# Expert result rows added to the output in DRAM by indirect stores, in place of rows kept, loaded and summed

## The edit

The result rows no longer go to a DRAM tensor of their own. The residual, x_res with the gated h, is stored to `out` first, as soon as it is ready for a batch; then each indirect store adds its 128 rows to the rows of `out` (`compute_op=ALU.add`). The weight of a row is multiplied by tanh of the gate where it is made, and both copies of a token carry the same token number. Two stores that add to the same row must not overlap, so each store waits until the store before it has landed; the first stores of a group also wait for the residual of its batches. The loads of the rows, the sums and the output stores at the end are gone.

```diff
--- before.py
+++ after.py
@@ -258,7 +258,6 @@
         uT_hi = sb(ctx, "upT_hi", [P, 2, EC * P], F32R)
         uT_lo = sb(ctx, "upT_lo", [P, 2, EC * P], F32R)
         Y = sb(ctx, "moe_rows", [P, Y_N, D])
-        YL = sb(ctx, "moe_tokens", [P, 2, 2, NT, D])
 
         bank = [ctx.enter_context(nc.psum_tensor(f"bank{i}", [P, 512], F32)) for i in range(8)]
 
@@ -295,11 +294,11 @@
         cst_in_s, pack_in_s, rope_s = sem("consts_loaded"), sem("pack_loaded"), sem("rope_loaded")
         x_s = [sem(f"x{b}_loaded") for b in range(B)]
         raw_s = [sem(f"raw{g}_loaded") for g in range(4)]
-        out_s, filled_s, fill_s = sem("out_stored"), sem("rows_filled"), sem("fill_ready")
+        filled_s, fill_s = sem("rows_filled"), sem("fill_ready")
+        out_s = [sem(f"out{b}_begun") for b in range(B)]
         sent_s = [sem(f"hn_rows{b}_sent") for b in range(B)]
         ht_s = [sem(f"chunk_rows{n}_loaded") for n in range(HT_SEMS)]
         sc_s = [sem(f"moe_rows{n}_stored") for n in range(Y_N)]
-        yl_s = [sem(f"moe_tokens{n}_loaded") for n in range(2)]
         const_s, hn2_s = sem("constants_made"), sem("hn_copied")
         made_s, s3_mm, s3_s, seen_s, rank_mm, slot_s, tbl_s = (sem(n) for n in
             ("numbers_made", "w3_scale_swapped_mm", "w3_scale_ready", "seen_ready", "rank_done", "slot_ready",
@@ -342,9 +341,9 @@
 
         w2y_s, w2clip_s, w2deq_s = sem("w2_scaled"), sem("w2_clipped"), sem("w2_dequant")
         w2t_s, w2s_s, w2hi_s, w2lo_s = sem("w2T_done"), sem("w2T_scaled"), sem("w2T_hi_ready"), sem("w2T_lo_ready")
-        hTt_s, hThi_s, hTlo_s, gate_s, upmm_s, silu_s, up_s, upT_s, uhi_s, ulo_s, y_mm, y_s, fin_s = (sem(n) for n in
+        hTt_s, hThi_s, hTlo_s, gate_s, upmm_s, silu_s, up_s, upT_s, uhi_s, ulo_s, y_mm, y_s = (sem(n) for n in
             ("tile_hnT_done", "tile_hnT_hi_ready", "tile_hnT_lo_ready", "gate_done", "up_done", "silu_ready",
-             "up_ready", "upT_done", "upT_hi_ready", "upT_lo_ready", "down_done", "moe_row_ready", "final_ready"))
+             "up_ready", "upT_done", "upT_hi_ready", "upT_lo_ready", "down_done", "moe_row_ready"))
 
         def kv_bank(b, t):
             return bank[6] if b else bank[(4, 7, 0, 1)[t]]
@@ -435,7 +434,6 @@
             return bank[(4, 5, 7)[i % 3]]
 
         sorted_rows = nc.dram_tensor("sorted_rows", (SORT_ROWS, ROW), F32, kind="Internal").ap()
-        moe_rows = nc.dram_tensor("moe_out", (2 * B * S, D), F32, kind="Internal").ap()
         FILL_ROWS = Hres[:, :, :].rearrange("p t d -> p (t d)")[:, 0:FILL * ROW].rearrange("p (r c) -> p r c", c=ROW)
 
         block = ctx.enter_context(nc.Block())
@@ -465,8 +463,17 @@
             sp.wait_ge(wt_s, WU_B)
             sp.dma_start(RAW1[:, 0:FT * P], raw3_in).then_inc(raw_s[3], 16)
 
+            def begin_out(b):
+                sp.wait_ge(hx_s, b + 1)
+                sp.dma_start(out[b].rearrange("(t p) d -> p t d", p=P),
+                             X[:, b * NT:(b + 1) * NT, :]).then_inc(out_s[b], 16)
+
+            for b in range(B - 1):
+                begin_out(b)
             for i in range(MT):
                 g = MG[GROUP_OF[i]]
+                if i == HT_N + 2:
+                    begin_out(B - 1)
                 if i == g.tile0:
                     for b in g.batches:
                         sp.wait_ge(sent_s[b], 16 * 2 * NT)
@@ -479,23 +486,8 @@
                 row = sp.value_load(TBL[0:1, 1, i:i + 1], min_val=0, max_val=SORT_ROWS - P)
                 sp.dma_start(HT[:, i % HT_N, :], sorted_rows[bass.ds(row, P), :]).then_inc(ht_s[CHUNK_OF[i][0] % HT_SEMS], 16)
 
-            tokens = moe_rows.rearrange("(k b t p) d -> b p k t d", k=2, b=B, p=P)
-            for b in range(B):
-                last = MG[B_GROUP[b]].tile0 + MG[B_GROUP[b]].tiles
-                for n in range(Y_N):
-                    sp.wait_ge(sc_s[n], 16 * len(range(n, last, Y_N)))
-                if b >= 2:
-                    sp.wait_ge(fin_s, b - 1)
-                for k in range(2):
-                    sp.dma_start(YL[:, b % 2, k, :, :], tokens[b, :, k, :, :]).then_inc(yl_s[b % 2], 16)
-                if b:
-                    sp.wait_ge(fin_s, b)
-                    sp.dma_start(out[b - 1].rearrange("(t p) d -> p t d", p=P),
-                                 X[:, (b - 1) * NT:b * NT, :]).then_inc(out_s, 16)
-            sp.wait_ge(fin_s, B)
-            sp.dma_start(out[B - 1].rearrange("(t p) d -> p t d", p=P),
-                         X[:, (B - 1) * NT:, :]).then_inc(out_s, 16)
-            sp.wait_ge(out_s, 16 * B)
+            for n in range(Y_N):
+                sp.wait_ge(sc_s[n], 16 * len(range(n, MT, Y_N)))
 
 
         @block.tensor
@@ -1244,8 +1236,8 @@
                 own.wait()
                 if b >= 2:
                     dve.wait_ge(sent_s[b - 2], 16 * 2 * NT)
-                dve.tensor_tensor(ZR[:, b % 2, :, :, ROW_W], Lg[:, 6, :, 0:2],
-                                  Lg[:, 9, :, 0:1].to_broadcast([P, NT, 2]), ALU.mult)
+                dve.scalar_tensor_tensor(ZR[:, b % 2, :, :, ROW_W], Lg[:, 6, :, 0:2], tgate[:, 1:2],
+                                         Lg[:, 9, :, 0:1].to_broadcast([P, NT, 2]), ALU.mult, ALU.mult)
                 dve.tensor_copy(ZR[:, b % 2, :, :, ROW_ID].bitcast(I32), IDS[:, b, :, :])
                 iota = cs("iota8").unsqueeze(1).to_broadcast([P, NT, E_])
                 for k in range(2):
@@ -1443,16 +1435,6 @@
                 if n in POST:
                     POST[n](B - 1)
 
-            b = B - 1
-            dve.wait_ge(yl_s[b % 2], 32 * (b // 2 + 1))
-            dve.wait_ge(hx_s, B)
-            dve.wait_ge(fin_s, b)
-            own.step(dve.tensor_tensor(YL[:, b % 2, 0, :, :], YL[:, b % 2, 0, :, :], YL[:, b % 2, 1, :, :], ALU.add))
-            own.wait()
-            xb = X[:, b * NT:(b + 1) * NT, :]
-            dve.scalar_tensor_tensor(xb, YL[:, b % 2, 0, :, :], tgate[:, 1:2], xb, ALU.mult, ALU.add)\
-               .then_inc(fin_s, 1)
-
 
         @block.scalar
         def _(act):
@@ -1716,7 +1698,7 @@
         def _(pool):
             own = Tally(pool, pool_own)
             pool.memset(nhalf[:, :], -0.5).then_inc(nhalf_s, 1)
-            pool.iota(IDS[:, :, :, :], [[S, B], [P, NT], [B * S, 2]], base=0, channel_multiplier=1)
+            pool.iota(IDS[:, :, :, :], [[S, B], [P, NT], [0, 2]], base=0, channel_multiplier=1)
             for g in MG:
                 of = slice(g.tile0, g.tile0 + g.tiles)
                 pool.iota(TILE_I[:, 0, of], [[1, g.tiles]], base=0, channel_multiplier=0).then_inc(made_s, 1)
@@ -1937,21 +1919,14 @@
 
             def store_row(i):
                 pool.wait_ge(y_s, i + 1)
+                for b in MG[GROUP_OF[i]].batches if i == MG[GROUP_OF[i]].tile0 else ():
+                    pool.wait_ge(out_s[b], 16)
+                if i:
+                    pool.wait_ge(sc_s[(i - 1) % Y_N], 16 * ((i - 1) // Y_N + 1))
                 pool.indirect_dma_start(
-                    moe_rows, bass.IndirectOffsetOnAxis(HT[:, i % HT_N, ROW_ID:ROW_ID + 1].bitcast(U32), 0),
-                    Y[:, i % Y_N, :], None, bounds_check=2 * B * S - 1, oob_is_err=False)\
+                    out.rearrange("b s d -> (b s) d"), bass.IndirectOffsetOnAxis(HT[:, i % HT_N, ROW_ID:ROW_ID + 1].bitcast(U32), 0),
+                    Y[:, i % Y_N, :], None, bounds_check=B * S - 1, oob_is_err=False, compute_op=ALU.add)\
                     .then_inc(sc_s[i % Y_N], 16)
-
-            def final(b):
-
-                pool.wait_ge(yl_s[b % 2], 32 * (b // 2 + 1))
-                y, y1 = (YL[:, b % 2, k, :, :].rearrange("p t d -> p (t d)") for k in range(2))
-                xb = X[:, b * NT:(b + 1) * NT, :].rearrange("p t d -> p (t d)")
-                own.step(pool.tensor_tensor(y, y, y1, ALU.add))
-                own.wait()
-                own.step(pool.tensor_scalar(y, y, tgate[:, 1:2], 1.0, ALU.mult, ALU.mult))
-                own.wait()
-                pool.tensor_tensor(xb, xb, y, ALU.add).then_inc(fin_s, 1)
 
             for i in range(MT):
                 if i == 1:
@@ -1959,8 +1934,6 @@
                 if i == 10:
                     send(B - 1)
                 store_row(i)
-                if i >= MT - 8 and (MT - 8 - i) % 2 == 0 and (i - MT + 8) // 2 < B - 1:
-                    final((i - MT + 8) // 2)
 
 
 # ---- launch: one core; the host only lays the arrays out ----
```

## The computation

```python
B, S, D, E, TOPK, FFN = 4, 512, 128, 8, 2, 448
x = x + tanh(g_xattn) * xattn_layer(layernorm(x), ctx)
hs = layernorm(x)
h  = hs + attention(rms(hs, g1)) @ qgroup(w_o).T
hn = rms(h, g2).reshape(T, D)                   # T = B * S = 2048 tokens
tv, ti = top_k(softmax(hn @ w_gate.T), TOPK)    # two experts for each token
rw = scatter(tv / sum(tv))                      # weight of each token and expert
moe = 0
for e in range(E):
    up  = silu(hn @ qgroup(w1[e]).T) * (hn @ qgroup(w3[e]).T)
    moe = moe + rw[:, e:e + 1] * (up @ qgroup(w2[e]).T)
return x + tanh(g_ffn) * (h + moe)
```

## Where the time went without the edit

| | |
|---|---|
| time, median of 3 runs | 652.42 us (650.91 to 654.5) |
| the profiled execution | 651.33 us, its span 649.4 us |
| busy, share of the span | TensorE (PE) 78%, VectorE (DVE) 76%, GpSimd (POOL) 58%, ScalarE (ACT) 51% |
| chain that ended last | PE 33%, DVE 33%, POOL 16%, ACT 9%, issue 7%, DMA 1% |
| 46 stores of expert rows on GpSimd | 45.5 us busy, 989 ns each, first at 516.9 us, last at 639.1 us |
| granted TensorE clock, mean | 0.891 of full speed |

### Profiler output for the unedited kernel

How to read it: one execution, slowest core, us unless ns; L and a number is a source line. 1 busy time by engine, 2 the same in 40 slices (tenths; PEclk the granted TensorE clock), 3 DMA queues, 4 the chain that set the end, 5 groups by cost and what they waited for, 6 DMA issues and landing times.

```text
span 649.4 us, 10717 instructions
## 1 busy us (share of the span) xinstructions
PE 505.3 (78%) x3106; PEld 418.7 (64%) x3106; DVE 494.7 (76%) x1365; ACT 329.0 (51%) x773; POOL 376.3 (58%) x623
## 2 busy tenths in 40 slices
PE   3685798842988999877698866997757898999990
PEld 3664758831655679655587645775546787999990
DVE  8989996989898987976688775886913458777771
ACT  2564475214576675663456745665523263455540
POOL 3106758354348963986737867766673164643373
PEclk9976988965899999897798968999965899999996
DMA  8960113000000000000000000000011011221222
GB/s 328 399 270 1 61 55 114 1 1 1 0 2 2 0 2 2 1 1 26 9 1 2 0 10 25 1 1 2 16 47 38 4 39 46 66 58 44 84 79 71
DMA packets 20218, 30.96 MB, mean 48 GB/s; under 512 B 2719, under 2 KB 17064, under 8 KB 19394
## 3 DMA queue, kind: packets, MB, share of 16 engines
q1 hardware_dynamic: 17666, 26.04, 11.6%
q0 software_dynamic: 2496, 4.24, 2.0%
HBM read 15.41 MB, written 15.78 MB: 48 GB/s over the span
## 4 chain that ended last, share of the span: by engine, by line
PE 33%; DVE 33%; POOL 16%; ACT 9%; issue 7%; DMA 1%; POOLq 0%; SPq 0%; DVEq 0%; ACTq 0%
PE bank L505 4%; PE bank L736 4%; POOL sorted_rows L1895 4%; DVE neg_max L1173 3%; PE bank L671 3%; PE bank L885 3%; ACT probsT_hi L1613 3%; ACT probs L1599 3%; PE bank L754 2%; DVE bn_parts L920 2%; DVE raw_odd L989 2%; POOL probs L1860 2%; POOL raw_odd L1741 2%; DVE probsT_lo L1191 2%; DVE z_norm_hn_rows L936 1%
## 5 line engine op out<-in xcount | busy, mean ns | idle before, releaser
L736 PE MATMUL bank<-kT,q_rope 128*128 128x256 f32 (+3 forms) x256 | 99.7, 487 | 12.3 <-ACT probs L1599 11.0
L1860 POOL TENSOR_SCALAR probs<-probs,inv_sum 128x512 f32<-128x512 f32 (+3 forms) x128 | 65.9, 534 | 57.9 <-DVE inv_sum L1181 57.9
L1191 DVE SCALAR_TENSOR_TENSOR probsT_lo<-bank,kv_scale,probsT_hi 128x512 fp32r<-128x512 f32 (+3 forms) x128 | 65.6, 542 | 39.1 <-ACT probsT_hi L1613 39.0
L1599 ACT ACTIVATE probs<-bank,neg_max 128x256 f32<-128x256 f32 (+3 forms) x128 | 67.2, 535 | 43.0 <-DVE neg_max L1173 42.9
L1940 POOL DMA_INDIRECT moe_out<-moe_rows,tile_rows x46 | 45.5, 989 | 71.4 <-DVE moe_rows L1421 66.8
L1613 ACT ACTIVATE probsT_hi<-bank,kv_scale 128x512 fp32r<-128x512 f32 (+3 forms) x128 | 64.6, 536 | 25.9 <-PE bank L754 25.7
L754 PE MATMUL bank<-consts,probs 128*128 128x128 f32 x320 | 49.9, 292 | 21.5 <-POOL probs L1860 21.5
L736 PEld LDWEIGHTS bank<-kT,q_rope 128*128 128x128 f32 x256 | 42.7, 205 | 29.9 <-ACT probs L1599 15.9
L1173 DVE TENSOR_REDUCE neg_max<-bank 128x1 f32<-128x256 f32 (+3 forms) x128 | 56.3, 479 | 1.6 <-PE bank L739 1.4
L754 PEld LDWEIGHTS bank<-consts,probs 128*128 128x128 f32 x320 | 38.4, 151 | 27.1 <-POOL probs L1860 23.2
L721 PE MATMUL bank<-xnT_hi,wqT_int 128*128 128x256 f32 x128 | 39.5, 327 | 19.1 <-DVE q_sin L1165 18.9
(11 more groups left out here) (279 smaller groups left out, 1507.9 us busy)
## 6 DMA issues: line engine op xcount, KB each, us to landing
sorted_rows<-h_res SPq DMA_DIRECT2D x9, 975.0 KB, 25.5
raw_odd<-in_raw SPq DMA_DIRECT2D x2, 1792.0 KB, 10.2
tile_rows<-sorted_rows SPq DMA_DIRECT2D x46, 65.0 KB, 1.9
moe_tokens<-moe_out SPq DMA_DIRECT2D x8, 256.0 KB, 3.4
raw_even<-in_raw SPq DMA_DIRECT2D x1, 1792.0 KB, 7.4
raw_even<-in_raw SPq DMA_DIRECT2D x1, 1280.0 KB, 9.3
pack<-in_pack SPq DMA_DIRECT2D x1, 1152.0 KB
x_res<-in_x SPq DMA_DIRECT2D x4, 256.0 KB, 3.7
```

The source lines that it names most:

```text
L736: pe.matmul(bank[bk][:, at:at + w], tok(Qr[:, g % 2, :], qt), kT[:, b % 2, h // REP, 0:w], start=True, stop=False)
L1191: ins = dve.scalar_tensor_tensor(PTl[:, c:c + w], bank[bk][:, at:at + w], kvscl[:, v:v + 1], PTh[:, c:c + w].bitcast(F32), ALU.mult, ALU.s ...
L1599: ins = act.activation(EB[:, g % 3, E_AT[qt]:E_AT[qt] + w], bank[bk][:, at:at + w], ACT.Exp, bias=nmx[:, g % 4, qt:qt + 1], accum_out=esum ...
L1860: ins = pool.tensor_scalar(e, e, rinv[:, g % 4, qt:qt + 1], 1.0, ALU.mult, ALU.mult)
```

## Expected

The chain of stores, 3.5 us a link against TensorE's 2.5 us a tile, was to be the bound: 524.65 + 43 x 3.5 + 13.05 + 2.7 = 690.9 us of span, with 2 to 3 us above it 693 us, range 672 to 724.

## On the chip

Change in run time: +10.7%.

| | before | after |
|---|---|---|
| time, median | 651.88 us (4 runs) | 722.15 us (4 runs, 720.33 to 723.52) |
| ratio | | 1.107, 95% interval 1.103 to 1.111 |
| the profiled execution | 651.33 us, span 649.4 us | 723.52 us, span 721.7 us |
| busy: PE, DVE, POOL, ACT | 505.3, 494.7, 376.3, 329.0 us | 536.6, 489.8, 392.9, 328.8 us |
| granted TensorE clock, mean | 0.891 | 0.857 |

The kernel is 10.7% slower, 70 us. Up to the first store the two traces agree: it starts at 516.92 us before and at 517.81 us after. The loss lies in the stage of the 46 tiles. Of the 72.3 us between the two spans 12.5 us lie between the second and the tenth store (33.3 us against 20.8 us) and 64.9 us between the eleventh and the last (145.5 us against 80.6 us). About 2 us come before the second store and in the row sends, and 7.1 us are won back after the start of the last store.

What follows compares the result with a forecast made beforehand.

Steps and rivals of the forecast that it cites:

- the second store: Start of the sum, in the last stage: the second store was taken to start at 524.65 us.
- the row sends: Eight row sends on GpSimd between the tenth and eleventh store; that stretch was counted at 13.05 us.
- The chain becomes the bound: Last stage, 46 tiles: stores waiting for each other's landing, 3.5 us a link, exceed TensorE's 2.5 us a tile.
- a free addition: Case in which adding to the old row costs a store nothing: span 673 us.
- The price of the addition on a link: Reading the old row in DRAM at each store: estimated 0.4 us, raising a link from 3.1 to 3.5 us.
- The gap to the next start: On GpSimd, from what it waited for to the start of the next store: 0.78 us a link.
- the last landing: End of the sum: the final store's landing after its start, 2.7 us.
- 1 us for the addition: Case in which the addition costs 1 us: span 717 us.
- What goes away at the end: Token loads from 641.27 us, last sum and last output store, some 8 us of span; also GpSimd sums between stores.
- The way to a faster kernel: Wait 0.3 us, addition free: link 2.4 us, TensorE keeps its pace, time 646 us; chance of faster 0.05.

## Looking back

### Why the prediction was right, and which term was too small

**The main cause.** The prediction was 693 us, slower, with a range of 672 to 724 us. The changed kernel takes 722.15 us against 651.88 us because each of the 46 adding stores waits for the landing of the one before it. A link of this chain, from one store's start to the next, takes 4.16 us (43 links, 8 and then 35; in the other two GpSimd has work of its own between the stores), and TensorE needs only about 2.5 us for a tile. With the addition kept and the wait taken away (two rows for each token, so that no two stores meet) the kernel took 645.48 us, with adding stores as long as in the changed kernel. With the wait kept and the addition taken away it took 678.01 us. With neither it took 639.52 us.

**The chain becomes the bound: right.** The prediction took a link as a store's landing plus the time from what GpSimd waited for to its next start. The trace shows just these two pieces: 3.2 us to the landing and 0.9 us to the next start. With a plain store, 2.2 + 0.9 us, the measured link was 3.16 us; the prediction had 3.1 us for that case, and its 673 us of span with a free addition compare with 675.0 us in the run without it. That is a little closer than its terms: that run's second store started 2.1 us earlier than assumed and its 43 links took 3.7 us more.

**The price of the addition on a link: too small.** It was estimated at 0.4 us, from no row, and was 1.0 us: with plain stores in the same chain a link took 3.16 us and the landing 2.2 us, with adding stores 4.16 and 3.2 us. 0.58 us of it is GpSimd's own instruction (1.56 us against 0.98 us), the other 0.4 us lies behind it. The gap to the next start was a smaller miss: 0.9 us, where 0.78 us had been read between the end of a row reduction and a store, not behind a landing. Three links were over 5 us. Over 43 links, 4.16 in place of 3.5 us makes 28.4 us. With the second store 1.4 us later, the row sends 0.6 us longer and the last landing 0.5 us longer, the predicted span of 690.9 us becomes 721.8 us; measured 721.7 us. The predicted 693 us missed by 29 us, and the time lies at the upper end of the range, mainly because of this one term: 0.6 us too little on 43 links is 26 us. The prediction had also worked out its sum with 1 us for the addition, 717 us of span. The time above the span was 1.8 us, not 2 to 3 us (723.52 us with a span of 721.7 us).

**The addition costs little off the chain and much on it.** Without waits it made the kernel 6.0 us slower (645.48 against 639.52 us), mostly since GpSimd worked off the backlog that stood behind its row sends at 1.87 us a store in place of 1.29 us. On the chain it cost 44 us (722.15 against 678.01 us), 1.0 us for each link.

**What goes away at the end: real, and larger than said.** Some 8 us were counted for the last loads, the last sum and the last output store. The kernel with neither the waits nor the addition was 13.3 us faster than the kernel before in the same comparison (639.52 against 652.86 us): of the 11.3 us between the two spans (649.4 and 638.1 us) 8.1 us are the tail, from 641.3 us on, and 3.5 us come from the last store, which starts at 635.57 in place of 639.11 us; its landing is 0.4 us longer. In the kernel before, GpSimd made three sums of some 3.5 us each ahead of and between its last seven stores. The chain takes this back several times over.

**The way to a faster kernel: its condition did not hold.** The prediction gave it a chance of 0.05: 646 us needed a gap of 0.3 us after a landing and a free addition. The gap was 0.9 us: the 0.3 us are what lies between two instructions that wait for nothing. With two adding stores in flight, on two rows for each token and so without the final sum, the kernel did reach 645.23 us.

**Not the cause.** The profile gives 111.0 us of GpSimd's idle time to VectorE's row reductions. The last three stores, whose rows were all ready, started 0.9 us after a landing like the others, and with two stores in flight the loss was gone with the same reductions. TensorE's granted clock fell to 0.83 and then 0.78 in this stage from 1.00 before. TensorE was busy in 50 of the last 83 us and not on the chain, and with two stores in flight its clock was 0.98 with the same work, so the lower clock is a consequence.

The page "DMA: Bandwidth & Descriptors" of the Trainium skill (section "Anatomy of one DMA — SWDGE (gpsimd) path") puts the fixed cost of such a DMA at about 2.0 us, most of it the wait for the receipt of the write, and generating descriptors at a small, variable part. It adds the bytes at 436 GB/s, by which the total for 64 KB would be 2.15 us, an estimate from that page; the 2.2 us of the plain store agree with it. By that rule fewer bytes would hardly shorten a link, only fewer waits in a row would; no run here varied the bytes. GpSimd's own instruction takes 0.98 of the 2.2 us, and 1.56 of the 3.2 us of an adding store. If that is the making of the descriptors, it is no small part here, and the measurement decides; no trace here splits what comes behind it. The same page's section "Rules for kernel authors" says why the wait can't just be dropped: an accumulating DMA reads its destination and writes it later, and a write in between is lost. No run here had two adding stores in flight on the same rows.

### What to carry to other kernels

A chain of dependent DMAs costs a landing plus a restart for each link (here 2.2 + 0.9 us plain, 3.2 + 0.9 us adding), and the adding chain did so with the DMA engines busy for a share of only 0.12 to 0.23; set this beside the time of one tile before trading a last pass for additions in place. Where it is longer, keep the destinations apart or keep two in flight on rows that can't meet: that took the loss of the stage away here, though those kernels still owe the final sum of a token's rows, which no run here priced. And when the profile names a short operation as the releaser of a long wait, look whether the waiting instruction needs that operation's result at all, or whether both were woken by the same event.

### What the runs showed of the hardware

An adding indirect store of 128 rows of 512 B keeps GpSimd 1.56 us, a plain one 0.98 us. It is also cut into more packets. The software queue of after, and of the run with plain stores in the same chain (packets, MB, share of 16 engines):

```profile
q0 software_dynamic: 7648, 4.25, 4.3%
```

```profile
q0 software_dynamic: 2496, 4.24, 1.9%
```

(7648 - 2496) / 46 = 112 packets more for each store at the same bytes. The share of the DMA engines stays small, and the same adding stores, started 2.3 us apart on average in place of 4.16 us, land in about the same time (3.4 us in the run without waits, 3.2 us in the chain). So it is latency and not load that the chain pays for.
